# Probs-times-V in two bursts of four key tiles in place of six smaller ones, in a four-layer graph attention kernel

### Which function is being tuned?

```python
Q = (x @ W_q + b_q).reshape(B, N, H, hd)      # K, V likewise; N = 1024, H = 8, hd = 32
scores = jnp.einsum('bihd,bjhd->bhij', Q, K) / jnp.sqrt(jnp.float32(hd))
scores = scores + (soul_bias + jnp.log(adjacency + EPS))[:, None, :, :]
attn = jax.nn.softmax(scores, axis=-1)
out = jnp.einsum('bhij,bjhd->bihd', attn, V).reshape(B, N, D)
```

### Which lines change?

The table of key tiles for the eight steps of a group is changed. Tiles 0 to 3 are issued in the second step, tiles 4 to 7 in the sixth. The number of matmuls, their order within a group, their operands and all waits are as before; the signal that a group's product is done comes with tile 7, in the sixth step in place of the seventh.

```diff
                     group, m = (s - 11) // 8, (s - 11) % 8
 
-                    tiles = [(), (0, 1), (2,), (3,), (4, 5), (6,), (7,), ()][m]
+                    tiles = [(), (0, 1, 2, 3), (), (), (), (4, 5, 6, 7), (), ()][m]
                     if 0 <= group < GROUPS:
```

### What does the profiler show before the change?

The page is one execution under the profiler, slowest core; times in us unless marked ns, Lnnn a source line. Parts: engine busy times, 40 slices in busy tenths (PEclk is TensorE's granted clock), DMA queues, the critical chain, the costliest instruction groups (busy, mean ns, idle before and its releaser), DMA issues.

```text
span 606.0 us, 11759 instructions; the slowest of 8 cores (597.2 to 606.0 us)
## 1 busy us (share of the span) xinstructions
PE 566.3 (93%) x4538; PEld 371.6 (61%) x4538; DVE 486.1 (80%) x900; ACT 448.0 (74%) x773; POOL 182.6 (30%) x136
## 2 busy tenths in 40 slices
PE   6976999999999898889999999899998899999994
PEld 4655666666668783666666666546865566656662
DVE  4786999999759986798989998573268998998976
ACT  4477999998745545599989898586157998998870
POOL 1022645444543306954434340220150030300001
PEclk9987999999999898899999999999998999999999
DMA  8796312112101423721010010100047010200001
GB/s 244 192 251 226 97 43 88 53 71 54 71 1 70 138 71 92 204 54 71 1 70 2 25 47 1 70 2 1 1 145 202 1 71 1 70 1 2 3 1 69
DMA packets 21222, 43.62 MB, mean 72 GB/s; under 512 B 2224, under 2 KB 9136, under 8 KB 20912
## 3 DMA queue, kind: packets, MB, share of 16 engines
q1 hardware_dynamic: 21168, 42.89, 23.4%
HBM read 35.54 MB, written 7.34 MB: 71 GB/s over the span
## 4 chain that ended last, share of the span: by engine, by line
PE 71%; DVE 9%; ACT 7%; issue 5%; DMA 5%; SPq 2%; POOL 1%; POOLq 0%; DVEq 0%; ACTq 0%
PE bank_tr L800 28%; PE bank_o L828 16%; PE bank_sc L791 12%; PE bank_sc L454 11%; ACT probs L1071 3%; DMA spill<-pt 2%; PE bank_tr L864 2%; DMA k_cat<-spill 2%; DVE probs L1409 2%; DVE probs L1193 2%; DMA pt<-in_x_cols 1%; ACT pt L499 1%; SPq L401 1%; ACT pt L1038 1%; ACT pt L500 1%
## 5 line engine op out<-in xcount | busy, mean ns | idle before, releaser
L1193 DVE CUSTOM_DVE_ANT_0 probs<-bank_sc,ring_adj 128x1024 f32<-128x1024 f32 x192 | 232.6, 1216 | 7.9 <-PE bank_sc L791 7.9
L800 PE MATMUL bank_tr<-ident,probs 128*128 128x128 f32 x1600 | 226.0, 282 | 7.8 <-ACT pt L1038 3.5
L800 PEld LDWEIGHTS bank_tr<-ident,probs 128*128 128x128 f32 x1600 | 183.0, 144 | 76.2 <-issue 45.2
L1071 ACT ACTIVATE probs<-probs,low_units 128x1024 f32<-128x1024 f32 x192 | 219.8, 1145 | 12.2 <-DVE low_units L1193 11.8
L1247 DVE COPY pt<-bank_tr 128x512 f32<-128x512 f32 x192 | 132.3, 689 | 38.0 <-PE bank_tr L800 35.4
L1038 ACT ACTIVATE pt<-bank_tr 128x512 f32<-128x512 f32 x208 | 122.3, 592 | 41.8 <-PE bank_tr L800 41.4
L791 PE MATMUL bank_sc<-k_cat,q_cat 96*128 96x512 f16 x384 | 117.5, 389 | 12.2 <-DMA k_cat<-spill 6.0
L828 PE MATMUL bank_o<-pt,v_sb 128*32 128x256 f32 x1536 | 110.2, 387 | 1.7 <-ACT pt L1038 1.7
L828 PEld LDWEIGHTS bank_o<-pt,v_sb 128*32 128x32 f32 x1536 | 36.6, 108 | 64.0 <-issue 51.8
L791 PEld LDWEIGHTS bank_sc<-k_cat,q_cat 96*128 96x128 f16 x384 | 37.5, 100 | 19.4 <-DMA k_cat<-spill 7.8
L709 POOL TENSOR_TENSOR small<-small,vec 128x4 f32<-128x4 f32 (+1 forms) x7 | 6.9, 980 | 125.6 <-DVE small L1295 125.6
(11 more groups left out here) (111 smaller groups left out, 566.3 us busy)
## 6 DMA issues: line engine op xcount, KB each, us to landing
ring_adj<-in_adj SPq DMA_DIRECT2D x32, 512.0 KB, 4.4
staged<-in_w_late SPq DMA_DIRECT2D x15, 256.0 KB, 2.7
spill<-pt SPq DMA_DIRECT2D x12, 256.0 KB, 3.2
k_cat<-spill SPq DMA_DIRECT2D x12, 256.0 KB, 6.4
spill<-pt SPq DMA_DIRECT2D x6, 512.0 KB, 5.7
q_cat<-spill SPq DMA_DIRECT2D x18, 128.0 KB, 3.2
q_cat<-spill SPq DMA_DIRECT2D x9, 256.0 KB, 4.6
k_cat<-spill SPq DMA_DIRECT2D x12, 128.0 KB, 3.1
```

The lines of the kernel that those rows point to most:

```text
L800: last = pe.transpose(bank_tr[:, turn.bank((*key, i)), q * P:(q + 1) * P], src[:, (4 * i + q) * P:(4 * i + q + 1) * P], ident[:, :])
L1071: act.activation(probs[:, s % PROBS, :], probs[:, s % PROBS, :], ACT.Exp, scale=-1.0, bias=low_units[:, s % PROBS:s % PROBS + 1], accum_ou ...
L1193: dve.tensor_tensor_reduce(probs[:, u % PROBS, :], bank_sc[:, 2 * (u % 2):2 * (u % 2) + 2, :], ring_adj[:, tile % 4, :], -1.0, BIG, ALU.ad ...
```

### How long did it take before?

| | before |
|---|---|
| median of 3 runs | 608.14 us (606.2 to 608.67) |
| the profiled execution's own span | 606.0 us, slowest of 8 cores (597.2 to 606.0) |
| PE (TensorE matmul) busy | 566.3 us, 93% |
| DVE (VectorE) busy | 486.1 us, 80% |
| ACT (ScalarE) busy | 448.0 us, 74% |
| POOL (GpSimd) busy | 182.6 us, 30% |
| PE in the chain of work that ended last | 71% |
| transposes of probs, line 800 | 226.0 us busy, 28% of the chain |
| probs times V, line 828 | 110.2 us busy, 16% of the chain |
| scores, line 791 | 117.5 us busy, 12% of the chain |

### What did the forecast say?

The prediction took TensorE as the limit in the attention stages, though not entirely after the change. Four fewer changes in 24 groups at 0.24 us gave 23 us; 60% of it, 14 us, gave 594 us, between 586 and 605.

### Faster or slower?

The edit cost 1.6% of the run time.

| | before | after |
|---|---|---|
| median of 4 runs | 608.40 us | 618.33 us |
| ratio to before, 95% interval | 1 | 1.0159 (1.0117 to 1.0201) |
| span of the profiled execution | 606.0 us | 617.6 us (core 3) |
| PE busy | 566.3 us | 551.3 us |
| ACT busy | 448.0 us | 449.0 us |

The kernel became slower by 1.6%, about 10 us. TensorE did become less busy, by 15.0 us, and yet the time rose: TensorE now waits.

A forecast was written before the change was run, and what follows sets the result against it.

The forecast's parts named there:

- TensorE sets the pace in the attention stages before the change: Last attention stage: TensorE busy 90.00 of 90.00 us, against 78.61 us for VectorE and 78.45 us for ScalarE.
- A change from scores to probs-times-V and back costs 0.24 us, so 23 us in all: TensorE in attention: four fewer changes in each of 24 groups, 0.24 us each, take 23 us off the path.
- VectorE has about two units in hand: Attention groups: two score slots and four probs buffers carry VectorE through most bursts; 60% of 23 us kept, 14 us.
- Where the starvation would be: First burst of a group, with reciprocal and output projection behind it in later attentions, will at times starve VectorE; no size given.
- The strongest way to the other side: TensorE gains no lead between bursts: a group takes 16.8 us, 1 us more, kernel 632 us; chance of slower 0.12.

### Why was the prediction wrong?

The main cause of the slowdown of 9.9 us: a burst of four key tiles (32 matmuls of probs times V, 1.87 us) leaves ScalarE without transposed probs to copy, and the second burst of each group of eight steps comes two steps behind a logarithm of 1.04 us on ScalarE. TensorE, whose transposes can run ahead of the copies only as far as three PSUM banks allow, then waits for ScalarE. By the starts of its matmuls it loses 2.07 us in a group with a logarithm, against 0.21 us before; that is 1.86 us more, while four changes of shape fewer saved it 4 x 0.29 = 1.16 us. The difference of 0.70 us is the rise of the group from 16.07 to 16.78 us. With the logarithms issued two steps later, in the step of the second burst, and nothing else altered, the changed kernel took 603.89 us in place of 618.33 and its group 15.84 us.

- **TensorE sets the pace in the attention stages before the change.** Right, but for 0.21 us of a group. Cutting 18 logarithms on ScalarE from 1024 columns to 8 left the group at 16.07 us in the old kernel (606.86 us in all, ratio 0.9965, 0.9930 to 1.0000).
- **A change from scores to probs-times-V and back costs 0.24 us, so 23 us in all.** Right in mechanism, somewhat small in size. The prediction took the time from the scores to the next transposes and left out that the eight transposes behind a burst are slower: 0.93 us against 0.87. With these 0.06 us a change costs 0.30 us. The runs say 0.29: with four bursts of two key tiles in place of six bursts, two changes fewer, a group took 15.49 us in place of 16.07 and the kernel 596.48 us, ratio 0.9773. The saving was then 24 x 4 x 0.29 = 28 us, an estimate. The Trainium skill ("TensorEngine Tiling (Array Packing)", Key Properties) says that a change of tiling mode drains TensorE. The 128x128 and 128x32 forms in the traces are such modes, and the 0.29 us agrees with the rule, though no run here separates a drain from another cost of the change.
- **VectorE has about two units in hand, "enough for most bursts", so 40% of the gain is given back.** This is the step that failed. It weighed VectorE, by score slots and probs buffers, and not ScalarE, by the three banks of the transposes. ScalarE's own time in a group is 15.10 us, more than VectorE's 14.57. With 0.89, 0.24 and 0.38 us of idle time that the two bursts put on it and 0.17 us of small gaps, that makes the 16.78 us of a group; before the change it was idle for 16.07 - 15.24 = 0.83 us. The average over eight steps hid two things: ScalarE's work is uneven, one step in eight carries the logarithm, and it is the slack just there that counts. The prediction gave back 9 us of 23; the runs gave back the whole saving and 9.9 us more, some 38 us by the 28 us estimated above.
- **Where the starvation would be.** The prediction put it at the first burst of a group, with reciprocal and projection behind it. With that burst alone made long (four bursts, of four, two, one and one tiles) the kernel took 600.66 us, and a group 15.70 us against 15.49 with four bursts of two: 0.21 us. Making the other burst long too, with nothing behind it but with the logarithm ahead of it, raised the group from 15.70 to 16.78 us although it saved two more changes. Putting the logarithm into that burst took 0.94 us off again.
- **The strongest way to the other side.** It was of the right kind, TensorE not regaining its lead between bursts, but it gave a group 1 us more and 632 us; the measured 0.7 us more came only in groups with a logarithm, and through ScalarE's copies. That its group of 16.8 us lies next to the measured 16.78 us is luck: it was built on VectorE's pace and on a group of 15.8 us before the change, where 16.07 was measured. The chance of 0.12 for it was too low for a schedule in which two engines were busy 95% (ScalarE, 15.24 of 16.07 us) and 92% (VectorE, 14.83 us) of a group.

What the traces say of the wait is a bubble that comes back in every group at the same place. The Trainium skill ("Perfetto Trace Analysis", Optimization Strategy) reads such repeating gaps as a possible sign of too little PSUM for the next tile. The trace after agrees as far as it goes: the longer wait, 1.13 us, ends when ScalarE empties one of three banks. No run had a fourth.

What stays open: with the logarithm cut short the changed kernel still waited 0.29 and 0.49 us ahead of its two bursts, and with the logarithm moved it was still slower than the kernel with four bursts of two (a group of 15.84 us against 15.49). How much of this is ScalarE's alone, and how much comes from VectorE, which was idle 1.49 us at one burst, no run told apart. Nor was a kernel run in which only the second burst is long.

### What carries over to other kernels?

When work of the busiest engine is gathered into longer runs, set the length of a run against what the next engines can still do without it, bank by bank and instruction by instruction in their program order; an average busy share doesn't show it. Look for the rare long instruction on those engines and in which step it falls: here the same logarithms cost 14 us ahead of the long run (618.33 us), while inside it the kernel was as fast as with the logarithms cut short (603.89 and 604.30 us). Half the gathering (runs of 1.00 us in place of 1.87 us) gained 2.3%, all of it lost 1.6%.

### What did the runs show of the hardware that was not expected?

A change of shape from scores to probs-times-V and back costs TensorE 0.29 us, and 0.06 us of it lies behind the burst, where the eight transposes take 0.93 us in place of 0.87. Busy time hides a part of it: four changes fewer lowered it by 0.92 us a group, 0.23 us each, because records of matmuls reach into the waits that came with the change, and 0.29 us shows only in the starts.

Moving a logarithm by two steps in the old kernel, where ScalarE seemed to have slack (busy 15.24 us of 16.07), lengthened a group from 16.07 to 16.19 us and the kernel by 0.4% (0.2% to 0.7%): at 95% busy, ScalarE had hardly any freedom here in where its long instructions go, though TensorE was the busiest engine.
